# A two-layer gated cross-attention block on eight cores: a silu put ahead of a tanh, and one row scaled by ScalarE instead of VectorE in two places

## The chip, the cores and the metric

The kernel runs on all 8 cores of one Trainium2 chip. Each core takes one of the eight batch entries, and no core talks to another. The metric is the device time in microseconds of the slowest core. A core has five engines that run their own instruction lists side by side: TensorE (PE, with its weight loads shown apart as PEld), VectorE (DVE), ScalarE (ACT), GpSimd (POOL) and SyncE (SP), which here only issues DMAs. Engines meet through semaphores.

## The reference, cut to what matters

Per batch entry `x` is 128 tokens by 128 features and `ctx` is 77 by 128. Four residual steps follow each other, each with a layer norm ahead of it:

```
x = x + tanh(g_xattn[0]) * xattn0(ctx, layernorm(x))       # masked softmax over 77 keys, merge matrix
x = x + tanh(g_ffn[0])   * ffn0(layernorm(x))
x = x + tanh(g_xattn[1]) * xattn1(layernorm(x), ctx)       # softmax(Q K^T / sqrt(128)) V
x = x + tanh(g_ffn[1])   * ffn1(layernorm(x))

ffn0:  x1 = x + silu(pw(causal_conv3(x)))
       logits = x1 @ router_w.T + router_b;  top 2 of 8, softmax over the two -> rw
       ye     = silu(x1 @ expert_w[e] + expert_b[e])           # 8 experts, 128x128 each
       moe    = (sum_e rw[e] * ye[e]) @ out_w.T + out_b
       h      = norm_w * (x1 + moe) / rms(x1 + moe)
       return h + ff_up(gelu(ff_down(h)))
ffn1:  scores = sigmoid(x @ router_w.T); best 4 of 8 groups, best 8 of 64 experts -> combine
       return sum_e combine[e] * (relu(x @ up[e])**2 @ down[e]) + relu(x @ shared_up)**2 @ shared_down
```

## The kernel before, in words

Everything is float32. One core works through its 128 tokens as one tile of 128 partitions, and every engine's list is written out by hand in one function, `flamingo_core`, with a section for each engine. Named semaphores (`signal(instruction, "name")`, `wait(engine, "name")`) set the order between engines; on one engine the order is that of the lines. All loads are issued by SyncE at the start, the large weights of the last step (`up_sb`, `down_sb`) last. There is no planner.

Three places matter here.

**First router and experts** (ScalarE L392 to L396, VectorE L508 to L523, TensorE L692 to L708). TensorE makes the router's logits and then the products of the experts in four chunks of two experts, 256 columns each, one chunk in one bank (`ez_ps`, `ez_done`). VectorE takes the two largest logits, forms their negative mean `mid`, and ScalarE turns the logits into `th = tanh(logit + mid)` (L393). VectorE makes of it the weights `rw` (L518). ScalarE takes the silu of each chunk (L396, tile `es`), VectorE multiplies each by its weights (L523, `es_w`), and TensorE sums the eight experts by transposing them into one bank (L702 to L708), which VectorE copies (`comb_T`, L527).

**The normalised row `h` of ffn0, gated** (VectorE L529 to L538, GpSimd L339 to L342, ScalarE L401 to L409, TensorE L720 to L738). ScalarE squares and sums (`rms_ssq`), GpSimd raises it to the power of minus a half (L306, `rstd[:, 2]`). VectorE has made `hp_n` (the row times the gated norm weight, L533), then makes the input of the gelu (L535) and `gh[:, 0:D] = (hp_n - hp_mean) * rstd` (L538); GpSimd makes the column `gh[:, MEAN_AT]` (L342). TensorE turns the gelu's input, adds `gh` to `x2T_ps` and `x2_ps`, then waits for the gelu (L406) and adds the last product (L737, L738).

**The second softmax** (VectorE L548 to L564, ScalarE L412 to L421, TensorE L743 to L757). VectorE makes the negated scores and their minimum. ScalarE takes the exponential (L415) and lets the engine sum the row on the way (`accum_out=total2`). After it comes a table load for the sigmoid (L416), and then the squares of the third norm (L418). VectorE multiplies the residual row `x2_ps` by the sum (`x2c_total`, L559) and copies the turned probabilities (`P_T`, L561). TensorE adds the two into `x3cT_ps`:

```
            wait(pe, "x2c_scaled")
            turned(x3cT_ps, x2c_total[:, 0:D], stop=False)
            pe.wait_ge(once["V_centred"], 2)
            wait(pe, "PT_copied")
            product(x3cT_ps, V_c[:, 0:D], P_T[:], "x3cT_done", start=False)
```

From the copy `x3c_T` (L564) the last step's products start (`raise_group`, L768), 18 blocks of two matmuls each in the groups 0 to 4. Then TensorE waits for `c_ready`, the routing weights of the last step, turns them (L783) and goes on. The routing weights come through the squares (L418), GpSimd's power (L306), the sigmoid (L421) and a chain of small VectorE instructions (L571 to L582).

`product` (L612), `turn` and `turned` (L618 to L624) and `keep_warm` (L632) are helpers, so the profile shows their lines. A float32 product shows as two matmuls.

Of the kernel before, what the change touches and what calls it, by code (L numbers as in the profile page):

```python
# [9 lines left out]
ALU = mybir.AluOpType  # L10
ACT = mybir.ActivationFunctionType
AX_X = mybir.AxisListType.X

P = 128
# [30 lines left out]
def flamingo_core(nc, head_in, xattn0_in, conv_in, expert_T, expert_b, ffn0_in, ff_up, xattn1_in, up_w, down_w, out):  # L45

    D = P
    LK = KEYS
    E0 = expert_T.shape[1] // D
    HID = ff_up.shape[0] - 1  # L50
# [19 lines left out]
    EPS_AT, MEAN_AT, DX = D, D + 1, D + 2  # L70
# [12 lines left out]
    with ExitStack() as ctx:  # L83
        def sb(name, shape, dt=F32):
            return ctx.enter_context(nc.sbuf_tensor(name, shape, dt))
# [35 lines left out]
        gated_merge = sb("gated_merge", [P, DX])  # L121
# [9 lines left out]
        g_ffu = sb("g_ffu", [HID + 1, DX])  # L131
# [6 lines left out]
        rstd = sb("rstd", [P, 5])  # L138
# [14 lines left out]
        V_c = sb("V_c", [LK, DX])  # L153
# [9 lines left out]
        lv = sb("lv", [P, 16])  # L163
        top0 = sb("top0", [P, 32])
        mid = sb("mid", [P, 1])
        th = sb("th", [P, E0])
# [7 lines left out]
        hp_n = sb("hp_n", [P, D])  # L174
        hp_mean = sb("hp_mean", [P, 1])
        gh = sb("gh", [P, DX])
        gelu_in = sb("gelu_in", [P, HID])
# [3 lines left out]
        neg_scores2 = sb("neg_scores2", [P, LK])  # L181
        neg_top2 = sb("neg_top2", [P, 1])
        att2 = sb("att2", [P, LK])
        inv_total2 = sb("inv_total2", [P, 1])
        P_T = sb("P_T", [LK, P])
        x2c_total = sb("x2c_total", [P, DX])
# [22 lines left out]
        bank = [ctx.enter_context(nc.psum_tensor(f"bank{n}", [P, 512], F32)) for n in range(8)]  # L209
# [6 lines left out]
        x2_ps, x2T_ps = x1_ps, x1T_ps  # L216
        logits0_ps, bias_ps, out_ffd_ps = bank[7][:, 0:E0], bank[3][:, 3 * P:3 * P + 1], bank[2][:, 0:HID + 1]
        V_ps, KT_ps = bank[1][0:LK, 0:D], bank[0][:, 0:LK]
        hp_ps, ffd_ps, geluT_ps = bank[7][:, 0:D + 1], bank[3][:, 0:HID + 1], bank[2][0:HID, 0:P]
# [3 lines left out]
        z_bank = bank[0:Z_BANKS]  # L223
        total, total2 = bank[7][:, 3 * P:3 * P + 1], bank[6][:, 3 * P:3 * P + 1]
        routed_ps, shared_ps, cT_ps = bank[6][:, 0:D], bank[5][:, 0:D], bank[3][:, 0:P]

        def sem(name):
# [21 lines left out]
            "mid_ready tanh_ready rw_ready ez_done es_ready weighted comb_done "  # L249
            "comb_copied hp_done out_ffd_done out_ffd_copied rms_ssq rms_rstd ffd_done hp_mean_ready hp_n_ready gelu_in geluT_done gelu_ready gh_ready gh_mean_ready "  # L250
            "x2_done x2T_done x2T_copied ln2_ssq ln2_rstd scores2_done scores2_ready exp2_ready PT_done "
            "PT_copied x3c_done x2c_scaled x3cT_done x3cT_copied ln3_ssq "
# [13 lines left out]
        def wait(eng, name):  # L266
            eng.wait_ge(once[name], 1)  # L267

        def signal(instruction, name):
            return instruction.then_inc(once[name], 1)  # L270
# [22 lines left out]
        def _(pool):  # L293
            g = nc.gpsimd
# [21 lines left out]
            g.memset(xc[:, EPS_AT:MEAN_AT], float(LN_EPS * D) ** 0.5).then_inc(once["eps_ready"], 1)  # L316
            for tile in (gated_merge, gh, g_ffu, V_c):
                g.memset(tile[:, EPS_AT:MEAN_AT], 0.0).then_inc(once["eps_ready"], 1)
# [20 lines left out]
            power(2, ssq[:, 2:3], "rms_ssq", "rms_rstd")  # L339
            wait(pool, "rms_rstd")  # L340
            wait(pool, "hp_mean_ready")
            signal(g.tensor_scalar(gh[:, MEAN_AT:], hp_mean[:], rstd[:, 2:3], None, ALU.mult), "gh_mean_ready")  # L342
            power(3, ssq[:, 3:4], "ln2_ssq", "ln2_rstd")
# [11 lines left out]
        def _(act):  # L355
# [35 lines left out]
            signal(a.activation(s_T[:], pw_ps, ACT.Silu, bias=conv_bias[:]), "silu_ready")  # L391
            wait(act, "mid_ready")  # L392
            signal(a.activation(th[:], lv[:, 0:E0], ACT.Tanh, bias=mid[:]), "tanh_ready")  # L393
            for n in range(CHUNKS):
                act.wait_ge(once["ez_done"], n + 1)
                a.activation(es[:, n * PAIR:(n + 1) * PAIR, :], ez_ps[n].rearrange("p (e d) -> p e d", d=D), ACT.Silu).then_inc(once["es_ready"], 1)  # L396
# [6 lines left out]
            wait(act, "KT_done")  # L403
            signal(a.activation(KT[:], KT_ps, ACT.Identity, bias=bk), "KT_copied")
            wait(act, "geluT_done")
            signal(a.activation(gl_T[0:HID, :], geluT_ps, ACT.Gelu), "gelu_ready")  # L406
# [7 lines left out]
            wait(act, "scores2_ready")  # L414
            signal(a.activation(att2[:], neg_scores2[:], ACT.Exp, bias=neg_top2[:], scale=-1.0, accum_out=total2), "exp2_ready")  # L415
            table(ACT.Sigmoid)  # L416
# [15 lines left out]
        def _(dve):  # L432
# [3 lines left out]
            def mark(instruction):  # L436
                chain[0] += 1
                instruction.then_inc(dve_chain, 1)
# [90 lines left out]
            wait(dve, "ffd_done")  # L529
            signal(v.tensor_copy(hp_mean[:], ffd_ps[:, HID:]), "hp_mean_ready")  # L530
            wait(dve, "rms_ssq")
            wait(dve, "g_norm_ready")
            signal(v.tensor_tensor(hp_n[:], hp_ps[:, 0:D], g_norm[:], ALU.mult), "hp_n_ready")  # L533
            wait(dve, "rms_rstd")
            signal(v.scalar_tensor_tensor(gelu_in[:], ffd_ps[:, 0:HID], rstd[:, 2:3], ffd_b, ALU.mult, ALU.add), "gelu_in")  # L535
            wait(dve, "hp_n_ready")
            wait(dve, "hp_mean_ready")
            v.tensor_scalar(gh[:, 0:D], hp_n[:], hp_mean[:], rstd[:, 2:3], ALU.subtract, ALU.mult).then_inc(once["gh_ready"], 1)  # L538

# [17 lines left out]
            wait(dve, "exp2_ready")  # L557
            wait(dve, "x2_done")
            signal(v.tensor_scalar(x2c_total[:], x2_ps, total2, None, ALU.mult), "x2c_scaled")  # L559
            wait(dve, "PT_done")  # L560
            signal(v.tensor_copy(P_T[:], PT_ps), "PT_copied")  # L561
            mark(v.reciprocal(inv_total2[:], total2))
            wait(dve, "x3cT_done")
# [45 lines left out]
        def _(pe):  # L609
            mm = nc.tensor.matmul  # L610

            def product(dst, a_, b_, name=None, start=True, stop=True):  # L612
                last = mm(dst, a_, b_, start=start, stop=stop)  # L613
                if name:
                    signal(last, name)
                return last
# [4 lines left out]
            def turned(dst, src, start=True, stop=True):  # L621

                rows = src.shape[0]
                return mm(dst, src, ident[0:rows, 0:rows], start=start, stop=stop, is_transpose=True)  # L624
# [106 lines left out]
            turned(x2T_ps, gh[:, 0:D], start=False, stop=False)  # L731
            wait(pe, "gh_mean_ready")
            product(x2_ps, ident[:], gh[:], start=False, stop=False)
# [14 lines left out]
            wait(pe, "scores2_ready")  # L748
            wait(pe, "x2c_scaled")
            turned(x3cT_ps, x2c_total[:, 0:D], stop=False)  # L750
            pe.wait_ge(once["V_centred"], 2)
            wait(pe, "PT_copied")
            product(x3cT_ps, V_c[:, 0:D], P_T[:], "x3cT_done", start=False)
            product(x3c_ps, ident[:], x2c_total[:], stop=False)
# [104 lines left out]
```

## Time and profile before

| | before |
|---|---|
| median of 3 runs | 42.37 us (42.18 to 42.47) |
| the profiled execution, its own time | 42.31 us |
| its span on the slowest core (core 1) | 40.5 us |
| spans of all cores | 39.9 to 40.5 us |
| PE busy | 36.8 us (91%) |
| DVE busy | 23.4 us (58%) |
| ACT busy | 23.3 us (58%) |
| POOL busy | 9.3 us (23%) |
| ACT_TABLE_LOAD | 5, 1283 ns each |

The span runs from the first to the last instruction of a core; the time holds some 1.8 us around it. Busy shares are means over stages with different limits, so the share of PE does not say that PE's work sets the end everywhere: waits between PE's instructions are shorter than the modelled ends of its matmuls in many places. A timeline row gives the start in us from the start of the span, the length of the row in us (of several instructions where it says x2 and more), the engine, the line, the operation and the tiles, and in brackets how long the engine was idle before it and what released it.

### The profile page before, as it was taken

The page shows a single profiled execution, that of the slowest core. Times are in us where ns is not written, and L with a number is a line of the kernel's source. Part 1 is how long each engine was busy: PE and PEld are TensorE (multiplying, and loading weights), DVE is VectorE, ACT ScalarE, POOL GpSimd, SP SyncE. Part 2 cuts the span into 40 slices and gives each one's busy share as a digit, 9 for nine tenths or more (in the row PEclk, how much of TensorE's full clock was granted, in tenths as well). Part 3 has the DMA queues.
Part 4 walks back from the last instruction along what each step waited for, and adds up shares of the span by engine and source line. Part 5 has one row for each costly group of instructions (what it writes and reads, how often), then busy time and mean ns, then how long its engine had stood idle before and what let it go on. Part 6 is the DMA issues. An engine that isn't in the chain of part 4 may idle for free.

```text
span 40.5 us, 826 instructions; the slowest of 8 cores (39.9 to 40.5 us)
## 1 busy us (share of the span) xinstructions
PE 36.8 (91%) x273; PEld 31.8 (78%) x273; DVE 23.4 (58%) x92; ACT 23.3 (58%) x55; POOL 9.3 (23%) x33
## 2 busy tenths in 40 slices
PE   2999999989999999999979999999999999999500
PEld 2657868868788789975827999999999999999300
DVE  2306693924957961672683458889999996000300
ACT  2904869366409995348995389999699760000000
POOL 3604704039400000803100470009450000000000
PEclk9999999999999999999999999999999999999999
DMA  0297794999898999999989710000000000000001
GB/s 0 31 281 55 94 219 124 314 277 306 254 294 262 340 297 339 395 362 291 352 275 378 310 60 0 0 0 0 0 16 0 0 0 0 0 0 0 0 23 42
DMA packets 1640, 6.07 MB, mean 150 GB/s; under 512 B 191, under 2 KB 868, under 8 KB 1508
## 3 DMA queue, kind: packets, MB, share of 16 engines
q1 hardware_dynamic: 1636, 6.02, 51.1%
q8 instruction: 2, 0.03, 0.4%
q14 instruction: 2, 0.02, 0.3%
HBM read 5.95 MB, written 0.07 MB: 149 GB/s over the span
## 4 chain that ended last, share of the span: by engine, by line
PE 85%; DVE 3%; ACT 2%; issue 2%; POOL 1%; DVEq 0%
PE bank L613 29%; PE bank L768 19%; PE bank L775 18%; PE bank L635 13%; PE bank L624 6%; POOL rstd L306 1%; ACT att L415 1%; ACT squares L378 1%; DVE x2c_total L559 1%; DVE x_out L606 1%; DVE neg_scores L551 1%; PE bank L619 1%; DVE neg_top L552 1%; DVEq L267 0%; DVEq L605 0%
## 5 line engine op out<-in xcount | busy, mean ns | idle before, releaser
L768 PE MATMUL bank<-x3c_T,up_sb 128*128 128x128 f32 x68 | 8.3, 276 | 0.0
L635 PE MATMUL bank<-const-bfloat16-1.0 128*128 128x256 bf16 x37 | 7.4, 355 | 0.8 <-PEq L851 0.8
L768 PEld LDWEIGHTS bank<-x3c_T,up_sb 128*128 128x128 f32 x68 | 7.9, 192 | 0.0
L775 PE MATMUL bank<-down_sb,hid 128*128 128x128 f32 x64 | 7.5, 275 | 0.0
L775 PEld LDWEIGHTS bank<-down_sb,hid 128*128 128x128 f32 x64 | 7.3, 192 | 0.0
L359 ACT ACT_TABLE_LOAD x5 | 6.4, 1283 | 0.8 <-PEq L851 0.7
L598 DVE TENSOR_TENSOR hid<-sq,c_T 128x512 f32<-128x512 f32 x8 | 6.2, 834 | 0.0
L635 PEld LDWEIGHTS bank<-const-bfloat16-1.0 128*128 128x128 bf16 x37 | 4.6, 132 | 2.0 <-issue 0.7
L426 ACT ACTIVATE relu<-bank 128x512 f32<-128x512 f32 (+1 forms) x9 | 5.0, 562 | 0.6 <-PE bank L768 0.6
L306 POOL TENSOR_TENSOR rstd<-ssq,neg_half 128x1 f32<-128x1 f32 x4 | 2.3, 565 | 12.7 <-ACT squares L378 12.7
L429 ACT ACTIVATE sq<-relu 128x512 f32<-128x512 f32 (+1 forms) x7 | 4.2, 600 | 0.2
L352 POOL TENSOR_TENSOR sq<-relu 128x512 f32<-128x512 f32 x2 | 2.1, 1040 | 3.5 <-ACT relu L426 3.5
L606 DVE SCALAR_TENSOR_TENSOR x_out<-bank,esum,x3s 128x128 f32<-128x128 f32 x1 | 0.4, 351 | 4.1 <-PE bank L775 4.1
L378 ACT ACTIVATE squares<-bank 128x129 f32<-128x129 f32 x4 | 1.1, 279 | 2.0 <-PE bank L613 2.0
L613 PE MATMUL bank<-expT,y_T 128*128 128x256 f32 x8 | 2.0, 389 | 0.0
L613 PEld LDWEIGHTS bank<-expT,y_T 128*128 128x128 f32 x8 | 1.4, 190 | 0.2
L523 DVE TENSOR_TENSOR es_w<-es,rw 128x256 f32<-128x256 f32 x4 | 1.5, 422 | 0.1
L396 ACT ACTIVATE es<-bank 128x256 f32<-128x256 f32 x4 | 1.4, 377 | 0.1
L624 PE MATMUL bank<-ident,es_w 128*128 128x128 f32 x8 | 1.3, 283 | 0.0
L455 DVE BATCH_NORM_STATS2 bn<-head 128x6 f32<-128x128 f32 x1 | 0.3, 294 | 1.7 <-DMA head<-head_in 1.7
L624 PEld LDWEIGHTS bank<-ident,es_w 128*128 128x128 f32 x8 | 0.9, 141 | 0.5 <-issue 0.3
L388 ACT ACTIVATE conv_taps<-bank,rstd 128x128 f32<-128x128 f32 x2 | 0.7, 368 | 0.6 <-POOL rstd L306 0.6
(193 smaller groups left out, 58.5 us busy)
## 6 DMA issues: line engine op xcount, KB each, us to landing
down_sb<-down_w SPq DMA_DIRECT2D x1, 2176.0 KB, 18.3
up_sb<-up_w SPq DMA_DIRECT2D x2, 768.0 KB, 11.6
up_sb<-up_w SPq DMA_DIRECT2D x1, 640.0 KB, 8.5
expT<-expert_T SPq DMA_DIRECT2D x1, 512.0 KB, 5.4
xattn<-xattn_in SPq DMA_DIRECT2D x1, 321.0 KB, 6.4
ffn<-ffn_in SPq DMA_DIRECT2D x1, 225.0 KB, 4.3
head<-head_in SPq DMA_DIRECT2D x1, 178.5 KB, 2.5
xattn<-xattn_in SPq DMA_DIRECT2D x1, 128.0 KB, 3.3
```

The lines of the kernel that those rows point to most:

```text
L306: signal(g.tensor_tensor(rstd[:, n:n + 1], var, neg_half[:], ALU.pow), rstd_name)
L352: g.tensor_tensor(sq[:, cols], relu[:, cols], relu[:, cols], ALU.mult).then_inc(squared_pool, 1)
L359: a.preload_act_table(function)
L378: signal(a.activation(squares[:, n, :], src, ACT.Square, scale=scale, accum_out=ssq[:, n:n + 1]), name)
L426: a.activation(relu[:, cols], z_bank[n % Z_BANKS][:, 0:cols.stop - cols.start], ACT.Relu).then_inc(relu_done, 1)
L429: a.activation(sq[:, cols], relu[:, cols], ACT.Square).then_inc(squared_act, 1)
L598: v.tensor_tensor(hid[:, (n - 1) * GW:n * GW].rearrange("p (j t) -> p j t", t=P), sq[:, group_slice(n)].rearrange("p (j t) -> p j t", t=P) ...
L613: last = mm(dst, a_, b_, start=start, stop=stop)
L624: return mm(dst, src, ident[0:rows, 0:rows], start=start, stop=stop, is_transpose=True)
L635: mm(bank[spare][:, 0:2 * P], bf16_ones[:, 0:P], bf16_ones, start=True, stop=True)
L768: last = mm(dst, up_sb[:, at:at + P], x3c_T[:], start=True, stop=True)
L775: last = mm(routed_ps, hid[:, at:at + P], down_sb[:, SH + at:SH + at + P], start=n == 1 and j == 0, stop=n == GROUPS and j == JB - 1)
```

## The change

1. In ScalarE's list the silu of the first chunk comes ahead of the wait for `mid` and the tanh; the other three follow the tanh.
2. `gh` is made by ScalarE in one instruction of 130 columns, `Copy` with scale `rstd`, from a new tile `hp_c`. VectorE fills `hp_c` ahead of the gelu's input: the mean column by the copy that went to `hp_mean`, the rest by a subtraction of one operation. GpSimd's instruction for the mean column and TensorE's wait for it are gone.
3. The exponential of the second softmax has no sum any more; VectorE sums the row by a reduction into `total2` (now in SBUF), and ScalarE scales the residual row by it, ahead of the table load for the sigmoid. TensorE adds the product with `P_T` first and the turned residual row second.

```diff
@@ gpsimd
-            for tile in (gated_merge, gh, g_ffu, V_c):
+            for tile in (gated_merge, hp_c, g_ffu, V_c):
                 g.memset(tile[:, EPS_AT:MEAN_AT], 0.0).then_inc(once["eps_ready"], 1)
...
             power(2, ssq[:, 2:3], "rms_ssq", "rms_rstd")
-            wait(pool, "rms_rstd")
-            wait(pool, "hp_mean_ready")
-            signal(g.tensor_scalar(gh[:, MEAN_AT:], hp_mean[:], rstd[:, 2:3], None, ALU.mult), "gh_mean_ready")
             power(3, ssq[:, 3:4], "ln2_ssq", "ln2_rstd")
@@ scalar
-            wait(act, "mid_ready")
-            signal(a.activation(th[:], lv[:, 0:E0], ACT.Tanh, bias=mid[:]), "tanh_ready")
             for n in range(CHUNKS):
+                if n == 1:
+                    wait(act, "mid_ready")
+                    signal(a.activation(th[:], lv[:, 0:E0], ACT.Tanh, bias=mid[:]), "tanh_ready")
                 act.wait_ge(once["ez_done"], n + 1)
                 a.activation(es[:, n * PAIR:(n + 1) * PAIR, :], ..., ACT.Silu).then_inc(once["es_ready"], 1)
...
             signal(a.activation(KT[:], KT_ps, ACT.Identity, bias=bk), "KT_copied")
+            act.wait_ge(once["eps_ready"], 5)
+            wait(act, "hp_mean_ready")
+            wait(act, "hp_centred")
+            wait(act, "rms_rstd")
+            signal(a.activation(gh[:], hp_c[:], ACT.Copy, scale=rstd[:, 2:3]), "gh_ready")
             wait(act, "geluT_done")
...
             wait(act, "scores2_ready")
-            signal(a.activation(att2[:], neg_scores2[:], ACT.Exp, bias=neg_top2[:], scale=-1.0, accum_out=total2), "exp2_ready")
+            signal(a.activation(att2[:], neg_scores2[:], ACT.Exp, bias=neg_top2[:], scale=-1.0), "exp2_ready")
+            wait(act, "total2_ready")
+            signal(a.activation(x2c_total[:], x2_ps, ACT.Copy, scale=total2[:]), "x2c_scaled")
             table(ACT.Sigmoid)
@@ vector
             wait(dve, "ffd_done")
-            signal(v.tensor_copy(hp_mean[:], ffd_ps[:, HID:]), "hp_mean_ready")
+            signal(v.tensor_copy(hp_c[:, MEAN_AT:], ffd_ps[:, HID:]), "hp_mean_ready")
             wait(dve, "rms_ssq")
             wait(dve, "g_norm_ready")
             signal(v.tensor_tensor(hp_n[:], hp_ps[:, 0:D], g_norm[:], ALU.mult), "hp_n_ready")
+            wait(dve, "hp_n_ready")
+            wait(dve, "hp_mean_ready")
+            signal(v.tensor_scalar(hp_c[:, 0:D], hp_n[:], hp_c[:, MEAN_AT:], None, ALU.subtract), "hp_centred")
             wait(dve, "rms_rstd")
             signal(v.scalar_tensor_tensor(gelu_in[:], ...), "gelu_in")
-            wait(dve, "hp_n_ready")
-            wait(dve, "hp_mean_ready")
-            v.tensor_scalar(gh[:, 0:D], hp_n[:], hp_mean[:], rstd[:, 2:3], ALU.subtract, ALU.mult).then_inc(once["gh_ready"], 1)
...
             wait(dve, "exp2_ready")
-            wait(dve, "x2_done")
-            signal(v.tensor_scalar(x2c_total[:], x2_ps, total2, None, ALU.mult), "x2c_scaled")
+            signal(v.tensor_reduce(total2[:], att2[:], AX_X, ALU.add), "total2_ready")
             wait(dve, "PT_done")
             signal(v.tensor_copy(P_T[:], PT_ps), "PT_copied")
-            mark(v.reciprocal(inv_total2[:], total2))
+            wait(dve, "total2_ready")
+            mark(v.reciprocal(inv_total2[:], total2[:]))
@@ tensor
             turned(x2T_ps, gh[:, 0:D], start=False, stop=False)
-            wait(pe, "gh_mean_ready")
             product(x2_ps, ident[:], gh[:], start=False, stop=False)
...
-            wait(pe, "x2c_scaled")
-            turned(x3cT_ps, x2c_total[:, 0:D], stop=False)
             pe.wait_ge(once["V_centred"], 2)
             wait(pe, "PT_copied")
-            product(x3cT_ps, V_c[:, 0:D], P_T[:], "x3cT_done", start=False)
+            product(x3cT_ps, V_c[:, 0:D], P_T[:], stop=False)
+            wait(pe, "x2c_scaled")
+            signal(turned(x3cT_ps, x2c_total[:, 0:D], start=False), "x3cT_done")
```

## Rows read from the trace of the kernel before

**Rows 1.** Spans and granted clock of the cores.

```profile
core 1: 40.5 us, clock 1.000
```

**Rows 2.** The chain that ended last: start, length, engine and tile.

```profile
20.56 0.37 DVE x2c_total L559
...
31.78 6.27 PE bank L775 x56
```

**Rows 3.** Timeline of the first router and experts: start, length, engine, line.

```profile
11.49 0.68 PE L613 MATMUL bank<-expT,y_T 128*128 128x256 f32 x2
...
12.20 0.30 ACT L393 ACTIVATE th<-lv,mid 128x8 f32<-128x8 f32 x1 [1.24 <-DVE mid L513]
...
12.41 0.36 ACT L396 ACTIVATE es<-bank 128x256 f32<-128x256 f32 x1
...
12.62 0.17 DVE L518 SCALAR_TENSOR_TENSOR rw<-th,half 128x8 f32<-128x8 f32 x1
12.67 0.37 ACT L396 ACTIVATE es<-bank 128x256 f32<-128x256 f32 x1
12.87 0.76 DVE L523 TENSOR_TENSOR es_w<-es,rw 128x256 f32<-128x256 f32 x2
...
13.92 0.42 DVE L523 TENSOR_TENSOR es_w<-es,rw 128x256 f32<-128x256 f32 x1
...
14.40 0.44 PE L624 MATMUL bank<-ident,es_w 128*128 128x128 f32 x2
```

**Rows 4.** Timeline around the gated row and the gelu.

```profile
16.17 0.29 DVE L533 TENSOR_TENSOR hp_n<-bank,g_norm 128x128 f32<-128x128 f32 x1
...
16.22 0.57 POOL L306 TENSOR_TENSOR rstd<-ssq,neg_half 128x1 f32<-128x1 f32 x1 [5.67 <-ACT squares L378]
...
16.82 0.25 DVE L535 SCALAR_TENSOR_TENSOR gelu_in<-bank,rstd,ffn 128x32 f32<-128x32 f32 x1 [0.36 <-POOL rstd L306]
...
16.99 0.34 DVE L538 TENSOR_SCALAR gh<-hp_n,hp_mean,rstd 128x128 f32<-128x128 f32 x1
...
17.45 0.27 ACT L406 ACTIVATE gl_T<-bank 32x128 f32<-32x128 f32 x1 [0.89 <-PE bank L619]
...
17.55 0.39 PE L613 MATMUL bank<-gh,ident 128*128 128x130 f32 x2
...
17.86 0.49 PE L613 MATMUL bank<-g_ffu,gl_T 33*128 33x130 f32 x2
```

**Rows 5.** One tile's instructions (ns min/median/max): ScalarE reading SBUF, then PSUM.

```profile
L367 ACT ACTIVATE xc<-head,neg_mean x1: 401/401/401, 4.0 to 4.0; 128x128 f32<-128x128 f32 x1
...
L388 ACT ACTIVATE conv_taps<-bank,rstd x2: 368/368/368, 9.4 to 9.8; 128x128 f32<-128x128 f32 x2
```

**Rows 6.** Timeline of the second softmax, to the third norm's squares.

```profile
19.84 0.23 DVE L552 TENSOR_REDUCE neg_top<-neg_scores 128x1 f32<-128x77 f32 x1
...
20.11 0.36 ACT L415 ACTIVATE att<-neg_scores,neg_top 128x77 f32<-128x77 f32 x1
...
20.37 0.15 ACT L415 ACTIVATION_READ_ACCUMULATOR att<-neg_scores,neg_top 128x1 f32 x1
20.55 1.28 ACT L359 ACT_TABLE_LOAD   x1
...
20.95 0.29 DVE L561 COPY P_T<-bank 77x128 f32<-77x128 f32 x1
...
21.39 0.46 PE L613 MATMUL bank<-P_T,V_c 77*128 77x128 f32 x2
...
22.33 0.28 ACT L378 ACTIVATE squares<-bank 128x129 f32<-128x129 f32 x1 [0.50 <-PE bank L613]
```

**Rows 7.** Timeline where TensorE takes the last step's routing weights.

```profile
26.19 0.29 DVE L582 SCALAR_TENSOR_TENSOR c_twice<-emr,sg 128x128 f32<-128x128 f32 x1
...
26.46 0.28 PE L768 MATMUL bank<-x3c_T,up_sb 128*128 128x128 f32 x1
...
26.57 0.29 PE L619 MATMUL bank<-ident,c_twice 128*128 128x128 f32 x1
```

More of the change, by code:

```diff
@@ L174, in flamingo_core @@
         hp_n = sb("hp_n", [P, D])
-        hp_mean = sb("hp_mean", [P, 1])
+        hp_c = sb("hp_c", [P, DX])
         gh = sb("gh", [P, DX])
@@ L183, in flamingo_core @@
         att2 = sb("att2", [P, LK])
+        total2 = sb("total2", [P, 1])
         inv_total2 = sb("inv_total2", [P, 1])
@@ L223, in flamingo_core @@
         z_bank = bank[0:Z_BANKS]
-        total, total2 = bank[7][:, 3 * P:3 * P + 1], bank[6][:, 3 * P:3 * P + 1]
+        total = bank[7][:, 3 * P:3 * P + 1]
         routed_ps, shared_ps, cT_ps = bank[6][:, 0:D], bank[5][:, 0:D], bank[3][:, 0:P]
@@ L249, in flamingo_core @@
             "mid_ready tanh_ready rw_ready ez_done es_ready weighted comb_done "
-            "comb_copied hp_done out_ffd_done out_ffd_copied rms_ssq rms_rstd ffd_done hp_mean_ready hp_n_ready gelu_in geluT_done gelu_ready gh_ready gh_mean_ready "
-            "x2_done x2T_done x2T_copied ln2_ssq ln2_rstd scores2_done scores2_ready exp2_ready PT_done "
+            "comb_copied hp_done out_ffd_done out_ffd_copied rms_ssq rms_rstd ffd_done hp_mean_ready hp_n_ready hp_centred gelu_in geluT_done gelu_ready gh_ready "
+            "x2_done x2T_done x2T_copied ln2_ssq ln2_rstd scores2_done scores2_ready exp2_ready total2_ready PT_done "
             "PT_copied x3c_done x2c_scaled x3cT_done x3cT_copied ln3_ssq "
```

## The prediction

> **What bounds the kernel now.** I read the cores first: core 1 is the slowest at 40.5 us, with the clock granted in full [rows 1], and the other cores show the same order of work at other offsets, so one core's trace is enough. The chain of waits comes next. It lists TensorE for 85% of the span by the page, but at the places of this change other engines stand in it, as VectorE's `x2c_total` [rows 2]. From the routing weights on TensorE runs without a pause: the last 56 matmuls are one unbroken piece of the chain [rows 2]. So what counts is how much later or sooner TensorE reaches that point. The rest is read from the timelines of the three stages that are touched.
>
> In the **expert stage** ScalarE waits 1.24 us for `mid` and starts the tanh at 12.20. The first chunk of the experts is complete at 11.49 + 0.68 = 12.17, practically the same moment. The first silu starts at 12.41, the second at 12.67 [rows 3]. `rw` starts at 12.62, 0.42 after the start of the tanh; the first multiplication starts at 12.87, 0.25 after `rw`, although its silu was over at 12.77. So the tanh, not the silu, is what VectorE gets last. Its multiplications end at 13.92 + 0.42 = 14.34, and TensorE's last pair starts at 14.40, 0.06 behind [rows 3]. This chain is on the path.
>
> In the **gated row** stage GpSimd's power ends at 16.79, and `gelu_in` starts at 16.82 and is the head of the later chain: gelu from 17.45 to 17.72, TensorE's first product with it at 17.86 [rows 4]. `gh` is over at 17.33, and the products that read it start at 17.55 and 17.66 (two of 0.28 in a row of 0.39, so 0.11 apart) [rows 4].
>
> In the **second softmax** the exponential and the read of its sum end at 20.52. The table load follows at 20.55 and ends at 21.83, half a microsecond ahead of the squares at 22.33 [rows 6]. In the last row group the routing weights are over at 26.19 + 0.29 = 26.48 and TensorE takes them at 26.57, exactly 0.11 after the matmul before it at 26.46 [rows 7]: neither TensorE nor the routing chain has any slack against the other there. Whichever of the two comes later after the change moves the rest of the kernel by its whole delay.
>
> **The change part by part.**
>
> *Silu ahead of tanh.* Nothing is added or removed; two instructions swap. The first silu can start at about 12.21, 0.04 after its chunk. The tanh then starts one start-to-start distance later. Before, silu to silu is 12.67 - 12.41 = 0.26 [rows 3], which gives 12.47 instead of 12.20, or 0.27 later. The second silu follows the tanh by the 0.21 of before and starts at 12.68, so it and those behind it stay where they were. `rw` moves to 12.89 and the first multiplication to 13.14. The multiplications follow each other every 0.34 (two of 0.42 in a row of 0.76); the fourth starts at 13.14 + 3 x 0.34 = 14.16 instead of 13.92, where it had waited a little for its silu [rows 3]. TensorE's last pair is **0.24 late**, and everything behind it. From below: with the 0.21 that lie between tanh and silu the tanh starts at 12.42, which makes 0.19. From above: if the tanh waits for the end of the silu (0.36 plus 0.04) it starts at 12.61, which makes 0.38. I take 0.24, since the row of two silus is the same instruction. The gain that the swap could have, a first `es` that is there 0.2 sooner, falls on nothing: VectorE cannot use it without `rw`.
>
> The Trainium skill, page "ScalarE: Activation LUTs", section "Step-by-step: what each stage is for", puts the engine's throughput at 1 element per cycle and lane, 0.833 ns each; an estimate from that page is 0.21 us for 256 columns, by which this term would be 0.19 instead of 0.24.
>
> *The gated row.* The subtraction starts at 16.17 + 0.29 + 0.04 = 16.50 and, by the 0.29 of `hp_n`, ends at 16.79, with the power [rows 4]. `gelu_in` stays at 16.82. ScalarE's copy starts at about 16.83 and takes 0.40 by the row that reads SBUF [rows 5], so `gh` is there at 17.23 instead of 17.33. ScalarE is then free 0.2 before the gelu needs it; the 0.89 of idle time before the gelu [rows 4] are the cover, and without them the copy would cost its 0.40. GpSimd loses an instruction that nobody waited for. TensorE could reach the gelu's product earlier: its last matmul with `gh` starts at 17.66, so it was free at 17.77, but started at 17.86, 0.14 after the gelu's end [rows 4]. The same distance, 0.15, lies between the end of `P_T` at 21.24 and its product at 21.39, while the routing weights are taken after 0.09 [rows 6, 7]. I read the 0.14 as the start-up behind several waits, not as a busy TensorE, and take **0** for this part. From below it is -0.09 (17.77); from above +0.05, if the subtraction holds `gelu_in` up.
>
> *The second softmax.* The exponential ends at 20.47, 0.05 sooner than the read of the sum. The sum is now VectorE's: start at 20.51, 0.23 by the reduction of the same 128x77 [rows 6], end 20.74. ScalarE scales at 20.78 and takes 0.37 by the row that reads PSUM [rows 5], until 21.15. What is queued behind it on ScalarE is the table load: 21.17 instead of 20.55, 1.28 long, end 22.45 [rows 6]. The squares start at 22.46 instead of 22.33, **0.13 late**: the half microsecond of slack is spent. The squares lead to GpSimd's power, the sigmoid and the routing weights, which had no slack [rows 7]. On the other branch `PT` is turned 0.05 sooner, `P_T` is over at 21.19, its product starts at 21.34 and 21.52, the turned residual row follows at 21.63 and ends at 21.90 instead of 21.39 + 0.46 = 21.85 [rows 6]: 0.05 late, since a third matmul now stands behind `P_T` that stood before it. The two branches meet at the routing weights, so the later counts: 0.13. From below 0, if the exponential is really over when its read begins (20.37) and the scaling is as short as 0.30; from above 0.30, if each of the two hand-overs takes 0.11 and the copy 0.40.
>
> The Trainium skill, page "ScalarE: Activation LUTs", section "What ACT_TABLE_LOAD costs", counts some 1.38 us of draining on top of the 1.28 of each load. By that the load of before would have held ScalarE from 20.55 to 23.2, but the squares start at 22.33 [rows 6], so the trace does not bear it out; with it the sum would be some 1.4 us more.
>
> **Sum.** 0.24 + 0 + 0.13 = 0.37 us on the profiled execution of 42.31 us, so 42.68; that execution is 0.06 below the median of the three runs (42.37), from which it would be 42.74. I say 42.7. About 1%, 0.42 us, is what a measurement of this kernel can tell from no change, so my forecast is "within 1%", on the slow side.
>
> **The rivals.**
>
> 1. *ScalarE does not overlap instructions that have waits of their own* (slower by over 1%). Then the tanh starts at 12.61 and the first part costs 0.38; with the 0.13 of the third part 0.51, or 42.82; with that part's upper bound 0.68, or 43.0. For it: both hand-overs are new and every 0.1 in them is on the path. Against it: silu follows silu after 0.26 at a length of 0.36 [rows 3]. It decides from a distance of 0.31 between the first silu and the tanh. Chance 0.35.
> 2. *The later parts pay back* (slower by little or not at all). The first part costs 0.19, TensorE takes the gelu at 17.77 (-0.09), and the table load ends before the squares: +0.1 in all, 42.4. For it: TensorE has the `gh` products behind it 0.1 sooner. Against it: the table load would have to come 0.13 sooner than worked out. Chance 0.16.
> 3. *Faster by over 1%.* The only sources are -0.09 at the gelu and some -0.1 at `PT`, 0.19 in all and 42.1 with the first part at nothing, so this asks for something that no row shows. Chance 0.06.
> 4. *The drain.* A load behind a copy costs what one behind a sum does not. At the second softmax the squares would wait until 21.17 + 2.66 = 23.8, 1.5 us late: 44.1. The row of the squares speaks against it [rows 6]. The 2.66 is the page's named above. Chance 0.03.
>
> My own case has 0.40.
>
> **How the numbers follow.** Slower by over 1%: 0.35 + 0.03 = 0.38. Within 1%: 0.40 + 0.16 = 0.56. Faster: 0.06. The range: the sum of the lower bounds is 0.19 - 0.09 + 0 = 0.10 (42.4), that of the upper 0.38 + 0.05 + 0.30 = 0.73 (43.0 to 43.1). I take 42.35 to 43.05, which leaves out cases 3 and 4 and the edges of 1 and 2.
>
> **What would show it.** First part: the tanh starts 0.26 after the first silu, and the last multiplication ends 0.24 later against the logits' copy; if the tanh still starts straight after `mid`, the step is wrong. Second part: `gh` over 0.1 sooner, and the gelu's product still 0.14 behind the gelu; if it is 0.05 behind, rival 2 gains. Third part: no read of the accumulator after the exponential, a table load that ends at the moment the squares start, and TensorE idle ahead of the transposition of the routing weights by about 0.1; if TensorE is not idle there, the routing chain was not what the delay fell on. My forecast is wrong above all if the table load still ends ahead of the squares, or if a hand-over to ScalarE takes 0.1 and more.

## The result and the profile after

The changed kernel takes 42.73 us (median of 20 runs, 42.42 at the lowest), the kernel before 42.30 us in the 20 runs beside it. The ratio is 1.0085, 95% interval 1.0058 to 1.0111, so the kernel after is slower by 0.36 us, which is within 1%. Predicted were 42.7 us and a slow-side "within 1%" from a sum of 0.37 us. The total is right, but two of its three terms are not, as the traces show. In some executions some cores ran at a lower clock (0.93 to 0.94 of the full one), or a core took longer at full clock, and the time was 0.4 to 2.7 us longer; the two medians hold these executions, the ratios leave them out, and of a trace I read only the cores at full clock.

The profiled execution took 42.74 us, its slowest core is core 6 with a span of 40.9 us. The page of after:

```profile
span 40.9 us, 826 instructions; the slowest of 8 cores (40.2 to 40.9 us)
...
PE 36.8 (90%) x273; PEld 31.9 (78%) x273; DVE 23.1 (57%) x92; ACT 23.9 (58%) x56; POOL 9.0 (22%) x32
```

TensorE's busy time is the same 36.8 us: the loss is waiting. The timeline of after in the expert stage, to be held against [rows 3] (this core is some 0.06 us later at its logits than the one shown there):

```profile
11.55 1.97 PE L619 MATMUL bank<-expT,y_T 128*128 128x256 f32 x8
...
12.27 0.38 ACT L395 ACTIVATE es<-bank 128x256 f32<-128x256 f32 x1 [1.25 <-PE bank L619]
...
12.55 0.29 ACT L393 ACTIVATE th<-lv,mid 128x8 f32<-128x8 f32 x1
12.74 1.21 ACT L395 ACTIVATE es<-bank 128x256 f32<-128x256 f32 x3
12.87 0.17 DVE L524 SCALAR_TENSOR_TENSOR rw<-th,half 128x8 f32<-128x8 f32 x1 [0.30 <-ACT th L393]
13.07 1.43 DVE L529 TENSOR_TENSOR es_w<-es,rw 128x256 f32<-128x256 f32 x4
```

The tanh starts 0.28 after the silu, and `rw` 0.32 after the tanh, where it was 0.42 before. The multiplications end at 14.50 instead of 14.34, which is 0.10 later once the 0.06 are taken off. The gated row, against [rows 4]:

```profile
16.32 0.29 DVE L539 TENSOR_TENSOR hp_n<-bank,g_norm 128x128 f32<-128x128 f32 x1
...
16.37 0.57 POOL L307 TENSOR_TENSOR rstd<-ssq,neg_half 128x1 f32<-128x1 f32 x1 [5.77 <-ACT squares L376]
...
16.81 0.28 DVE L542 TENSOR_SCALAR hp_c<-hp_n,hp_c 128x128 f32<-128x128 f32 x1 [0.20 <-DVE hp_n L539]
17.01 0.24 DVE L544 SCALAR_TENSOR_TENSOR gelu_in<-bank,rstd,ffn 128x32 f32<-128x32 f32 x1
...
17.27 0.40 ACT L408 ACTIVATE gh<-hp_c,rstd 128x130 f32<-128x130 f32 x1 [0.55 <-DVE hp_c L542]
...
17.64 0.27 ACT L410 ACTIVATE gl_T<-bank 32x128 f32<-32x128 f32 x1
17.73 0.14 PEld L630 LDWEIGHTS bank<-ident,gh 128*128 128x128 f32 x1 [0.32 <-ACT gh L408]
...
17.89 0.39 PE L619 MATMUL bank<-gh,ident 128*128 128x130 f32 x2
...
18.21 0.49 PE L619 MATMUL bank<-g_ffu,gl_T 33*128 33x130 f32 x2
```

The subtraction starts 0.20 after `hp_n`'s end, ScalarE's scaling 0.18 after the subtraction's end. `gh` is over 1.35 after the start of `hp_n`; before it was 1.16. TensorE is now idle 0.32 for `gh`, and the gelu's product starts 0.30 after the gelu instead of 0.14. But it starts as far behind the products that read `gh` as before: the second of them starts at 17.89 + 0.11 = 18.00, so 0.21 ahead of it, and before at 17.66, 0.20 ahead of it [rows 4]. So it was `gh`, not the gelu, that this product came behind in the kernel before as well, by a hair; e9 below tries that. The second softmax, against [rows 6], and the routing weights, against [rows 7]:

```profile
20.43 0.36 ACT L419 ACTIVATE att<-neg_scores,neg_top 128x77 f32<-128x77 f32 x1
...
20.82 0.23 DVE L564 TENSOR_REDUCE total<-att 128x1 f32<-128x77 f32 x1
...
21.09 0.37 ACT L421 ACTIVATE x2c_total<-bank,total 128x130 f32<-128x130 f32 x1 [0.30 <-DVE total L564]
21.21 0.29 DVE L566 COPY P_T<-bank 77x128 f32<-77x128 f32 x1 [0.16 <-PE bank L625]
...
21.48 1.28 ACT L357 ACT_TABLE_LOAD   x1
...
22.26 0.29 DVE L570 COPY x3c_T<-bank 128x128 f32<-128x128 f32 x1 [0.69 <-PE bank L630]
...
22.77 0.28 ACT L376 ACTIVATE squares<-bank 128x129 f32<-128x129 f32 x1
...
26.62 0.29 DVE L588 SCALAR_TENSOR_TENSOR c_twice<-emr,sg 128x128 f32<-128x128 f32 x1
...
26.97 0.14 PEld L625 LDWEIGHTS bank<-ident,c_twice 128*128 128x128 f32 x1
```

The load ends at 22.76 and the squares start at 22.77, without idle time in brackets: the load holds them. From the exponential they are 2.34 away, before 2.22. TensorE loads the routing weights 0.06 after VectorE has made them. On all cores its matmul starts 0.14 to 0.15 after the one before it, instead of 0.11: it was idle for some 0.03, not for the predicted 0.1.

To compare kernels I measured the same distances on each core, from timeline rows, and took the median over the cores. All are in us; "logits" is the start of VectorE's first maximum over the router's logits, "squares 3" and "squares 4" those of the last two norms.

| from to | before | after | e1 | e2 | e3 | e4 |
|---|---|---|---|---|---|---|
| logits to copy of comb_T | 3.20 | 3.30 | 3.30 | 3.20 | 3.20 | 3.20 |
| copy of comb_T to squares 3 | 3.51 | 3.71 | 3.52 | 3.71 | 3.51 | 3.52 |
| start of hp_n to end of gh | 1.16 | 1.36 | 1.16 | 1.36 | 1.16 | 1.16 |
| exponential to x3c_T | 1.77 | 1.83 | 1.77 | 1.78 | 1.83 | 1.83 |
| exponential to squares 4 | 2.22 | 2.34 | 2.22 | 2.22 | 2.35 | 2.28 |
| routing weights on TensorE to x_out | 11.59 | 11.62 | 11.59 | 11.58 | 11.62 | 11.59 |
| logits to x_out | 26.48 | 26.87 | 26.59 | 26.65 | 26.61 | 26.54 |

The last row holds the whole loss: 0.39 on the trace, 0.36 by the times.

### The profile page after: what moved, and what is told of

Its sections match the earlier page's. It is cut to its first block, busy times and chain, and to the rows that moved or that the text cites. A ratio compares the mean times of both kernels' runs of the same rounds, so it can differ in the third digit from the quotient of the medians.

```text
span 40.9 us, 826 instructions; the slowest of 8 cores (40.2 to 40.9 us)
## 1 busy us (share of the span) xinstructions
PE 36.8 (90%) x273; PEld 31.9 (78%) x273; DVE 23.1 (57%) x92; ACT 23.9 (58%) x56; POOL 9.0 (22%) x32
## 4 chain that ended last, share of the span: by engine, by line
PE 85%; DVE 4%; issue 2%; ACT 2%; ACTq 0%; DVEq 0%
PE bank L619 27%; PE bank L773 19%; PE bank L780 17%; PE bank L641 15%; PE bank L630 5%; PE bank L625 1%; ACT gh L408 1%; ACT squares L376 1%; DVE x_out L612 1%; DVE hp_n L539 1%; DVE x_T L553 1%; DVE P_T L566 1%; DVE hp_c L542 1%; ACTq L268 0%; DVEq L611 0%
```

## The experiments

The verdicts rest on the distances in the traces, which agree from core to core within 0.03 us (e7's `x3c_T` alone within 0.05). Only e6, e8, e11 and e12 have a ratio of times beside them.

**e1, the first part alone.** The edit is the first part of the change's diff, on the kernel before:

```diff
             for n in range(CHUNKS):
+                if n == 1:
+                    wait(act, "mid_ready")
+                    signal(a.activation(th[:], lv[:, 0:E0], ACT.Tanh, bias=mid[:]), "tanh_ready")
```

> Only the first part of the change: the first silu ahead of the tanh. Theory (as the trace of after reads): the tanh starts 0.3 us later, but its delay is partly absorbed, since rw had waited for VectorE's own half; from the logits' first maximum to the copy of comb_T it takes 3.30 us instead of 3.20, and the time grows by 0.10 us (ratio 1.002). Rival (my prediction): the whole 0.24 us reaches comb_T, 3.44 us, ratio 1.006.

Measured: 3.30 us to comb_T's copy, so 0.10 more than before, and 26.59 in all, 0.11 more. The rival's 3.44 did not come. The first multiplication starts 0.52 after the tanh, in the kernel before 0.67.

**e2, the second part alone.** The two instructions that matter, of the second part's diff:

```diff
+            signal(v.tensor_scalar(hp_c[:, 0:D], hp_n[:], hp_c[:, MEAN_AT:], None, ALU.subtract), "hp_centred")
...
+            signal(a.activation(gh[:], hp_c[:], ACT.Copy, scale=rstd[:, 2:3]), "gh_ready")
```

> Only the second part: gh centred by VectorE and scaled by ScalarE. Theory: this is where most of the loss is; from comb_T's copy to the squares ahead of the second attention 3.71 us instead of 3.51, and the time grows by 0.20 us (ratio 1.005). Rival (my prediction): nothing, 3.51 us, ratio 1.000, in which case the 0.20 us seen in after come out of a combination with the first part.

Measured: 3.71 us, as in after, and 26.65 in all, 0.17 more than before (0.20 at the squares, of which the stages behind give 0.03 back). This is the largest of the three losses, and it needs no other part.

**e3, the third part alone.** ScalarE's lines; VectorE's and TensorE's are those of the third part's diff:

```diff
-            signal(a.activation(att2[:], ..., accum_out=total2), "exp2_ready")
+            signal(a.activation(att2[:], ...), "exp2_ready")
+            wait(act, "total2_ready")
+            signal(a.activation(x2c_total[:], x2_ps, ACT.Copy, scale=total2[:]), "x2c_scaled")
             table(ACT.Sigmoid)
```

> Only the third part: second softmax summed by VectorE, residual row scaled by ScalarE, the order of TensorE's two products swapped. Theory: the table load is pushed behind the scaling and ends when the squares can start; from the exponential to the squares 2.34 us instead of 2.22, the time grows by 0.10 us (ratio 1.002). Rival: on its own, with the stage earlier, the load is hidden and the time is that of before or 0.05 us less.

Measured: squares 2.35 after the exponential, 26.61 in all, 0.13 more. The three parts alone add up to 0.11 + 0.17 + 0.13 = 0.41, against 0.39 together: within the spread of the cores they do not interact.

**e4, the third part without the table load behind it** (the diff is against e3).

```diff
-            table(ACT.Sigmoid)
...
-            signal(a.activation(sg[:], logits1_ps, ACT.Sigmoid, scale=rstd[:, 4:5]), "sigmoid_ready")
+            signal(a.activation(sg[:], logits1_ps, ACT.Tanh, scale=rstd[:, 4:5]), "sigmoid_ready")
```

> The third part alone, with the last router's sigmoid replaced by a tanh, which needs no table load behind the exponential (the sigmoid is left out, so the routing weights are others). Theory: the load is what delays the squares; without it they follow the exponential by 2.22 to 2.28 us (bound by TensorE's five matmuls, 0.05 us later than before), TensorE takes the routing weights without a stall, and 0.06 to 0.10 us of the part's 0.10 come back. Rival: the squares are as late as with the load (2.34 us), since it is TensorE's third matmul behind P_T that delays x3c.

Measured: squares 2.28 after the exponential, 26.54 in all. Half of the loss came back (0.07 of 0.13), so both stated causes are real and each has its share: the load, and the third matmul behind `P_T`. TensorE takes the routing weights 6.46 us after the exponential in the kernel before, 6.52 in e4 and 6.55 in e3. So of the 0.12 by which the squares are late only some 0.08 arrives there, and the lateness of `x3c_T` alone accounts for 0.05 to 0.06 of it. The last 0.03 come up behind the routing weights (11.62 to x_out instead of 11.59): where TensorE has had to wait for them, its next matmul starts 0.17 after theirs instead of 0.13. A row of e4's timeline: ScalarE is idle again before the squares, waiting for TensorE.

```profile
20.79 0.37 ACT L418 ACTIVATE x2c_total<-bank,total 128x130 f32<-128x130 f32 x1 [0.30 <-DVE total L560]
...
22.41 0.28 ACT L379 ACTIVATE squares<-bank 128x129 f32<-128x129 f32 x1 [1.25 <-PE bank L615]
```

**e5, the second part with its satisfied waits moved ahead** (the diff is against e2).

```diff
+            act.wait_ge(once["eps_ready"], 5)
+            wait(act, "hp_mean_ready")
             wait(act, "KT_done")
...
-            act.wait_ge(once["eps_ready"], 5)
-            wait(act, "hp_mean_ready")
             wait(act, "hp_centred")
             wait(act, "rms_rstd")
...
+            wait(dve, "hp_mean_ready")
             wait(dve, "rms_ssq")
...
             wait(dve, "hp_n_ready")
-            wait(dve, "hp_mean_ready")
```

> The second part alone, with its waits that are long satisfied moved ahead: ScalarE waits for the eps columns and the mean column before KT, VectorE for the mean column before hp_n, so one wait is left before the subtraction and two before ScalarE's scaling. Theory (a start behind several waits costs some 0.1 to 0.2 us more than behind one): the subtraction starts 0.04 us after hp_n instead of 0.20, gh ends 0.1 to 0.2 us sooner than in the second part alone (1.36 after the start of hp_n there, 1.20 here), and 0.10 to 0.20 us of the part's 0.20 come back. Rival: the gap comes from the subtraction reading a column and a row of two tiles that were just written; then gh ends at 1.36 as before and nothing comes back.

Measured: `gh` ends 1.15 after the start of `hp_n` instead of 1.36, and the kernel takes 26.51, so 0.14 of the 0.17 came back. The remaining 0.03 are of the same kind: the wait that now stands ahead of `hp_n` makes that instruction 0.06 later (1.35 behind comb_T's copy instead of 1.29). The rows of e5, where the subtraction starts 0.03 after the end of `hp_n` at 16.09:

```profile
15.80 0.29 DVE L536 TENSOR_TENSOR hp_n<-bank,g_norm 128x128 f32<-128x128 f32 x1 [0.15 <-ACT squares L375]
...
16.12 0.29 DVE L538 TENSOR_SCALAR hp_c<-hp_n,hp_c 128x128 f32<-128x128 f32 x1
...
16.54 0.40 ACT L406 ACTIVATE gh<-hp_c,rstd 128x130 f32<-128x130 f32 x1 [0.39 <-POOL rstd L306]
```

The same arithmetic on the same engines costs almost nothing when the satisfied waits stand elsewhere. What was lost in the second part is the start-up of two instructions behind two and four waits. Most of it lay at the subtraction, 0.17 of the 0.21 by which `gh` comes sooner. ScalarE's scaling still stands behind two waits in e5 and starts 0.13 after the subtraction's end (16.41) and 0.09 after GpSimd's power, where it had 0.18 behind the subtraction; e5 doesn't show what it would take behind one.

It is not a rule for every pair of waits on VectorE. In after, `rw` stands behind the tanh and behind VectorE's own `half`, which was over 0.27 sooner, and it starts 0.03 after the tanh's end; the first multiplication stands behind `rw` and the first silu, long over, and starts 0.03 after `rw`. Why the pair ahead of the subtraction costs 0.17 more than that is open.

**e6 and e12, the kernel before with TensorE's satisfied waits moved ahead.** Neither has any part of the change. Both also move the router's bias product behind the products with `G` and leave out two matmuls that only keep TensorE busy (`keep_warm`).

```diff
             product(x1_ps, ident[:], xc[:], stop=False)
+            pe.wait_ge(xattn0_loaded, 16)
+            wait(pe, "b_row_ready")
+            wait(pe, "b_mean_ready")
+            wait(pe, "ones_row_ready")
             turned(x1T_ps, xc[:, 0:D], stop=False)
-            pe.wait_ge(conv_loaded, 16)
-            wait(pe, "rms_eps_ready")
-            product(logits0_ps, ones_pp[0:1, :], r0b[0:1, :], stop=False)
-            pe.wait_ge(xattn0_loaded, 16)
-            wait(pe, "b_row_ready")
-            wait(pe, "b_mean_ready")
-            wait(pe, "ones_row_ready")
             wait(pe, "G_copied")
...
+            pe.wait_ge(conv_loaded, 16)
+            wait(pe, "rms_eps_ready")
             product(bias_ps, pw_T, dwb, "bias_ready")
-            keep_warm(4, 2)
+            product(logits0_ps, ones_pp[0:1, :], r0b[0:1, :], stop=False)
...  # g_ffu_ready, gl_ones_ready: ahead of KT_copied
...  # bqK_copied: ahead of keep_warm(2, 10); scores2_ready and V_centred, which exp2_ready and x2c_scaled imply, dropped
```

> The kernel before with none of the three parts, but with TensorE's long satisfied waits moved ahead of the last one at five places (the first attention's G, the taps, the gelu's product, x2c_total, P_T); the router's bias product stands behind the x1 products in place of two keep-warm matmuls. Theory: each of these products then starts some 0.05 us behind its releaser instead of 0.11 to 0.30; the gelu's product follows the gelu's end by 0.05 to 0.06 instead of 0.14, P_T's by about 0.09 instead of 0.15, G's by 0.06 instead of 0.30; in all 0.3 to 0.4 us faster than before (ratio 0.991 to 0.993). Rival: the 0.14 behind the gelu is TensorE being busy with gh or a fixed latency; then the distances stay and the time is that of before.

> The same kernel as e6, timed once more for its interval: 0.3 to 0.45 us faster than before, ratio 0.990 to 0.993, whichever theory of the change holds. It is the version that would beat both kernels; the rival is that its gain was the chance of a few runs, ratio 0.997 to 1.000.

Measured: e6 has a ratio of 0.9895 (0.978 to 1.0009), which doesn't tell it from no change, then e12 0.9904 (0.9881 to 0.9928). So this version is 0.4 us faster than before and beats both kernels. From e6's timeline:

```profile
6.65 0.29 DVE L482 COPY G<-bank 77x130 f32<-77x130 f32 x1 [0.27 <-PE bank L613]
...
6.99 0.30 PEld L613 LDWEIGHTS bank<-G,xattn 97*128 97x128 f32 x2
...
7.74 0.29 DVE L488 COPY x_T<-bank 128x128 f32<-128x128 f32 x1
...
8.15 0.74 PEld L613 LDWEIGHTS bank<-pwk,x_T 128*128 128x128 f32 x6
...
20.27 0.29 DVE L561 COPY P_T<-bank 77x128 f32<-77x128 f32 x1
...
20.61 0.30 PEld L613 LDWEIGHTS bank<-P_T,V_c 77*128 77x128 f32 x2 [0.18 <-DVE P_T L561]
```

The load of `G`'s product starts 0.05 after the copy's end (6.94), and that of `P_T`'s 0.05 after 20.56, where the kernel before had 0.11. At the taps two waits still stand together, and there the load starts 0.12 after 8.03, as in the kernel before: a control inside the same kernel. `x3c_T` comes 1.71 after the exponential instead of 1.77. But the gelu's product gains nothing, and copy to squares 3 stays at 3.52: the product starts 0.20 after the last matmul that reads `gh` with one wait ahead of it, as it did with three.

The larger part of the gain lies at `G`, and it can't be put down to the waits alone. The rows of before there:

```profile
7.08 0.29 DVE L482 COPY G<-bank 77x130 f32<-77x130 f32 x1 [0.58 <-PE bank L613]
...
7.36 0.38 PE L613 MATMUL bank<-conv,ones_pp 1*128 1x8 f32 x2
...
7.67 0.30 PEld L613 LDWEIGHTS bank<-G,xattn 97*128 97x128 f32 x2
```

`G` is there at 7.37, when TensorE has just begun the router's bias product. The load of `G`'s product starts 0.30 after that on this core and 0.25 on six of the eight, but on every core 0.18 after the last matmul of the bias product. In e6 the bias product stands behind. So 0.20 of the gain comes from moving that product and the waits together, in shares that no run separates; only the 0.06 in the second softmax is the waits' alone. The traces place 0.26 of the 0.4; the rest is not placed, since ahead of `G` cores and executions differ by more than that.

**e7, the third part with TensorE's order of before** (the diff is against e3).

```diff
+            wait(pe, "x2c_scaled")
+            turned(x3cT_ps, x2c_total[:, 0:D], stop=False)
...
-            product(x3cT_ps, V_c[:, 0:D], P_T[:], stop=False)
-            wait(pe, "x2c_scaled")
-            signal(turned(x3cT_ps, x2c_total[:, 0:D], start=False), "x3cT_done")
+            product(x3cT_ps, V_c[:, 0:D], P_T[:], "x3cT_done", start=False)
```

> The third part alone, with TensorE's order of before (the residual row turned first, the product with P_T second). Theory: P_T is ready 0.04 us behind x2c_total, so x3c_T comes within 0.03 us of what the third part alone gives (1.83 after the exponential), the squares still start at the end of the table load (2.34), and the loss stays 0.10 to 0.13 us. Rival: the swapped order is what costs; then x3c_T comes at 1.72 to 1.77 and the loss falls to 0.05 or less.

Measured: `x3c_T` at 1.87, squares at 2.34, 26.61 in all, the same loss as e3. `x3c_T` is 0.04 later than in e3 (on three of the four cores read; on the fourth it is at 1.83), so the swap of the products was worth something to that branch. On those three TensorE takes the routing weights 6.56 after the exponential and 0.11 after the matmul before, without idling: there `x3c_T` decides and not the load, and the two branches are equally late within 0.01.

**e8, the order of two waits ahead of `rw`.**

```diff
-                wait(dve, "tanh_ready"); own()
+                own(); wait(dve, "tanh_ready")
```

> The kernel before, with VectorE's two waits ahead of rw in the other order (its own count first, the tanh second), nothing else. Theory: before, rw waited on VectorE's own half (which ends with the tanh) behind the tanh's wait, and this is why the swap of silu and tanh cost 0.10 and not 0.24; with the order changed rw starts 0.33 to 0.38 after the tanh's start instead of 0.42. Whether the first es_w moves depends on the first silu, which ends 0.1 before it: at most 0.04 us of time. Rival: 0.42 stays, whatever the order.

Measured: 0.40 instead of 0.42 from the tanh to `rw`, and 0.67 to the first multiplication as before, so the rival holds within 0.02; ratio 1.0004 (0.9915 to 1.0092). My explanation by the order of the waits falls. What stands is the comparison of the distances: with the tanh late (e1) the two starts behind it, each behind the same two waits as before, come 0.15 sooner in all.

**e9 and e10, without the matmuls that read gh**, e9 on the kernel before, e10 on e6:

```diff
-            turned(x2T_ps, gh[:, 0:D], start=False, stop=False)
-            product(x2_ps, ident[:], gh[:], start=False, stop=False)
```

> The kernel before without TensorE's three matmuls that read gh (left out: the h term of the residual; its waits stay). It asks what holds the gelu's product. Theory: gh and the gelu are two chains of equal length, and TensorE needs 0.20 us from its last gh matmul to the gelu's product; without the gh matmuls the product starts 0.05 to 0.11 us behind the gelu's end instead of 0.14, and the squares come 0.03 to 0.09 us sooner (comb_T's copy to the squares 3.42 to 3.48 instead of 3.51). Rival (my prediction): the 0.14 is the start-up behind several waits; it stays and the squares do not move.

> The kernel with fewer waits (e6) without the three gh matmuls (same term left out). Theory: with one wait and nothing ahead of it the gelu's product starts 0.05 us behind the gelu, where e6 had 0.10 behind it and 0.20 behind the last gh matmul. Rival: 0.10 stays, so it is a latency of this product itself.

The diff leaves the waits in place: with the matmuls gone, the gelu's product stands behind five waits in e9 and behind three in e10 (`gh_ready`, `gh_mean_ready`, `gelu_ready`), not behind one, as e10's expectation has it.

Measured: in e9 the squares come at 3.48, 0.03 sooner; in e10 at 3.52, since its gelu starts 0.67 after its input and not 0.63. The rows of e10: the gelu ends at 17.08, the load starts 0.11 behind it, behind three waits of which two are long satisfied.

```profile
16.81 0.27 ACT L406 ACTIVATE gl_T<-bank 32x128 f32<-32x128 f32 x1 [0.93 <-PE bank L619]
17.19 0.29 PEld L613 LDWEIGHTS bank<-g_ffu,gl_T 33*128 33x128 f32 x2 [0.65 <-DVE gh L538]
17.22 0.46 PE L613 MATMUL bank<-g_ffu,gl_T 33*128 33x130 f32 x2 [0.45 <-ACT gl_T L406]
```

In e9 and e5, behind five and three waits, the load starts 0.11 after the gelu too. That is the distance of the other places where a satisfied wait stands beside the fresh one; no run has this product behind the gelu alone. In the kernel before it is 0.15 by the median of the cores: TensorE still had the matmuls with `gh`, which held the product by some 0.03 to 0.04 more. That is the number that matters: the chain through `gh` and the chain through the gelu end within 0.04 us of each other, `gh`'s last, and a delay of `gh` goes through whole.

**e11, all three parts with TensorE's waits moved ahead.** The edit is e6's on the changed kernel.

> All three parts, with TensorE's waits moved ahead as in e6. Theory: the three losses are in chains that TensorE's early stages do not touch, so they stay: 0.35 to 0.40 us slower than e6, and about the time of before (ratio 0.998 to 1.002). Rival: with TensorE starting sooner behind its releasers some of the loss is covered; ratio 0.994 or less.

Measured: ratio to the kernel before 1.0054 (1.0014 to 1.0094), logits to x_out 26.89, against 26.43 in e12. The rival falls, and the theory's 0.35 to 0.40 was too small as well. The loss is 0.46 there, not 0.39: the 0.06 that e6 gains in the second softmax cannot arrive, since the squares are held by the table load at 2.34 with the change and wait only for TensorE (2.16) without it.

## Why the prediction was right in its total, point by point

- **Silu ahead of tanh: 0.24 predicted, 0.10 measured.** The start of the tanh was right (0.28 behind the silu in after, 0.26 predicted), and so was TensorE's last pair being tied to the fourth multiplication. The step that failed is "the tanh, not the silu, is what VectorE gets last". I carried the 0.67 from the tanh to the first multiplication over to the new order as a fixed length. It is 0.52 when the tanh comes alone, since in the kernel before the tanh, VectorE's `half` and the first silu end within 0.3 us: `rw` starts 0.11 behind `half`, which ends 0.01 after the tanh, and the first multiplication 0.08 behind `rw`, where in after each starts 0.03 behind the one releaser that is fresh. The row that should have warned me is in [rows 3]: the first silu was over at 12.77, `rw` at 12.79; they tied. The shares of what is absorbed, 0.15 here and 0.04 at the fourth multiplication, are read off the rows; why two releasers that end together cost up to 0.1 was tried once (e8) and is open.
- **Gated row: 0 predicted, 0.17 to 0.20 measured.** The bounds (-0.09 to +0.05) were too narrow as well. The step that failed is the price of the hand-overs: I gave each 0.04, and they took 0.20 (subtraction behind `hp_n`) and 0.18 (scaling behind the subtraction), as e5 shows by taking the satisfied waits away: 0.03 and 0.13, and `gh` 0.21 sooner. I had read the start-up behind several waits off TensorE's rows, even as an argument for 0, and did not charge it to the two engines on which the change adds waits. The term of the copy itself was right: 0.40. The second failed step is the cover. I took TensorE to be free 0.11 after the start of its last matmul with `gh`, at 17.77; the product behind it starts 0.20 after that matmul in the kernel before, in after and in e6 alike, so the 0.09 of freedom was not there. The 0.14 behind the gelu, which I read as a start-up behind several waits, was TensorE being held by `gh`, though only just: behind the waits alone the load starts 0.11 after the gelu (e9). There was no slack for `gh` at all. The prediction had named a hand-over to ScalarE of 0.1 or more as a sign of being wrong, and that sign came: 0.18 here, though 0.04 at the second softmax.
- **Second softmax: 0.13 predicted, 0.12 to 0.13 measured.** Each link is in the rows: reduction 0.23, copy 0.37, load 0.02 behind it, squares 0.01 behind the load, `x3c_T` 0.06 late against 0.05. The mechanism was the two branches that meet at the routing weights with almost no slack; e4 takes one away and the other's 0.06 remains. The bookkeeping was less exact than the total: I let the whole 0.13 of the squares arrive, but the routing chain had some 0.03 of slack, so 0.08 arrives, and 0.03 more come up behind it, which I had not foreseen.
- **The drain of the load** (rival 4) is not there: the squares start 0.01 after the load's 1.28 in after. The Trainium skill, page "ScalarE: Activation LUTs", section "What ACT_TABLE_LOAD costs", adds 1.38 us; no run of this case shows it, and by my estimate the change would have cost some 1.4 us more with it.
- **Rival 1** (no overlap on ScalarE) fell: the distance was 0.28, under the 0.31 from which it was to decide. The prediction's other price for this distance was an estimate of 0.21 us for 256 columns, from the rate that the same page of the Trainium skill gives in the section "Step-by-step: what each stage is for"; the trace has 0.28, so that was too short.

So the sum of 0.37 met the measured 0.36 to 0.39 because -0.14 and +0.20 nearly cancel, and that is luck. One term of the three was right and two were missed.

## What to carry to other kernels

Before moving an instruction to another engine, list every wait the new place gets: here the arithmetic was of equal length, and two starts behind two and four waits came 0.16 and 0.14 us later than the 0.04 that I had given each. Where such a start is on the path, try its long satisfied waits ahead of an earlier instruction: at VectorE's subtraction that gave 0.17 back, in TensorE's second softmax 0.06, and at VectorE's `rw` in after there was nothing to win. Look also for a product that stands between a releaser and its follower: moving one such product on TensorE together with its waits gave 0.20, and with the 0.06 this was the one version faster than both kernels. Look at the distance behind the engine's own last instruction, too, before you put a gap down to waits. Do not carry a distance from releaser to follower over to a new order when a second releaser ended within 0.1 us of the first. And on ScalarE an instruction that is put ahead of a table load moves the load with it: compare the load's end with its next user, not its start.

## What the runs showed of the hardware that I had not expected

- Behind one fresh wait TensorE's weight load starts 0.05 to 0.06 us after the releaser's end (`G`, `P_T`, `x2c_total` in e6; `gh` in before and after). With long satisfied waits beside it, it starts 0.11 to 0.12 after, whether they are one (`P_T` in before, the taps), two (`x2c_total` in before, the gelu's product in e5 and e10) or four (the gelu's product in e9).
- On VectorE the pair ahead of the subtraction cost 0.20 against 0.03 (e2, e5), but `rw` and the first multiplication in after start 0.03 behind theirs with such a pair. What makes the difference is open.
- A table load starts 0.02 us after the instruction before it and lets the next one start 0.01 us after its own 1.28, with a copy ahead of it as with an accumulator read.
